# A four-stage transformer block on one core: Mixer normalisation on ScalarE as scale and shift, and a reordered joint of attention and feed-forward

## What was changed

In Mixer the normalisation of sequences 0 to 2 leaves DVE. POOL computes, beside the root, mean times root (128x8); ACT negates it and then writes r = r * rstd + shift, eight activations of 128x128, after its exponential of step 13 of the next sequence. The store of the result is asked for at step 15 in place of 14. The last sequence stays as it was.

At the joint: `normed` moves ahead of `score 1 1` in LAST (so the root on POOL comes before two additions and a scaling), `turned` moves behind `score 1 4`; the last two additions of the last pair go to DVE; the first residual stays in PSUM and is normalised from there; the weight splits 3 and 4 on DVE move behind the tokens' split; the second chunk's inputs are loaded earlier, and its projection runs between the first chunk's gates and its hidden layers instead of between the two hidden layers.

```diff
@@ LAST
-        score 0 3, score 1 0, sum -1, pv 0 1, pv 0 2, pv 0 3, invert -1, drain 0, project, score 1 1, scale -1
-        score 1 2, normed, score 1 3, pv 1 0, pv 1 1, pv 1 2, turned, score 1 4, score 1 5, pv 1 3, sum 0, invert 0
-        pv 1 4, pv 1 5, scale 0, score 1 6, score 1 7
+        score 0 3, score 1 0, sum -1, pv 0 1, pv 0 2, pv 0 3, invert -1, drain 0, project, normed, score 1 1
+        scale -1, score 1 2, score 1 3, pv 1 0, pv 1 1, pv 1 2, score 1 4, turned, score 1 5, pv 1 3, sum 0
+        invert 0, pv 1 4, pv 1 5, scale 0, score 1 6, score 1 7
...
+    def on_vector(g, c, j):
+        return isinstance(g, int) and g == ITERS - 1 and c == 1 and j >= 6
...
@@ SyncE, attention
-            for g in (ITERS - 2, ITERS - 1):
-                send(g - 1, 1)
-                send(g, 0)
+            send(ITERS - 3, 1)
+            send(ITERS - 2, 0)
+            send(ITERS - 2, 1)
+            gated.load_second(sp)
+            send(ITERS - 1, 0)
...
@@ POOL, attention
-                    if kind == "score" and at[1] > 0:
+                    if kind == "score" and at[1] > 0 and not on_vector(g, *at):
                         add(g, *at)
...
@@ DVE, attention
+            def late_add(g, c, j):
+                lo = first_lo(c, j)
+                dve.wait_ge(s_free, exp_no(g, c, j) + 1)
+                dve.wait_ge(add_done, add_no(g, c, j))
+                dve.tensor_tensor(acc[:, c, :, lo:BANK], acc[:, c, :, lo:BANK], e[:, exp_no(0, c, j) % ESLOTS, :, lo:BANK],
+                                  ALU.add).then_inc(add_done, 1)
...
+                    elif kind == "score" and on_vector(g, *at):
+                        late_add(g, *at)
...
@@ PE, gated
-                    if k == 2 * KC - 1 and not last:
+                    if k == 2 * KC - 1 and not first and not last:
                         project(i + 1)
...
             gated(0, True)
+            project(1)
             pe.wait_ge(raw_lo, len(WEIGHTS))
             body(0, True, False)
...
@@ DVE, gated
-                src = first if isinstance(i, int) and i == 0 else py
-                dve.tensor_tensor(r1[:, :, :], src[:, :, :], xt[:, :, :], ALU.add).then_inc(chain, 1)
-                moments(r1, at + 1)
+                src, dst = (first, first) if isinstance(i, int) and i == 0 else (py, r1)
+                dve.tensor_tensor(dst[:, :, :], src[:, :, :], xt[:, :, :], ALU.add).then_inc(chain, 1)
+                moments(dst, at + 1)
...
             if part == "normed":
-                normed(r1, x1n, 0)
-                weights_lo(3)
-                weights_lo(4)
+                normed(first, x1n, 0)
                 return
             if part == "turned":
                 tokens_lo(0)
+                weights_lo(3)
+                weights_lo(4)
                 return
...
@@ SyncE, Mixer
-                    if k == 14 and b > 0:
+                    if k == 15 and b > 0:
                         store(b - 1)
...
@@ POOL, Mixer
                 pool.tensor_tensor(rstd[:, :], ve[:, :], mhalf[:, :], ALU.pow).then_inc(pow_done, 1)
+                if b + 1 < BATCH:
+                    pool.wait_ge(pow_done, 2 * b + 1)
+                    pool.tensor_tensor(shift[:, :], mv[:, :, 0], rstd[:, :], ALU.mult).then_inc(pow_done, 1)
...
@@ ACT, Mixer
+            def normed(b):
+                act.wait_ge(pow_done, 2 * (b + 1))
+                act.activation(nshift[:, :], shift[:, :], ACT.Copy, scale=-1.0).then_inc(shift_ok, 1)
+                act.wait_ge(shift_ok, b + 1)
+                for t in range(NT):
+                    m = act.activation(r[:, t, :], r[:, t, :], ACT.Identity, bias=nshift[:, t:t + 1], scale=rstd[:, t:t + 1])
+                m.then_inc(y_ok, 1)
...
                     step(STEPS * b + k)
...
+                    if b > 0 and k == 13:
+                        normed(b - 1)
...
@@ DVE, Mixer
             def normed(b):
-                dve.wait_ge(pow_done, b + 1)
+                dve.wait_ge(pow_done, 2 * b + 1)
                 for t in range(NT):
                     m = dve.tensor_scalar(r[:, t, :], r[:, t, :], mv[:, t, 0:1], rstd[:, t:t + 1], ALU.subtract, ALU.mult)
                 m.then_inc(y_ok, 1)
...
                 elif k == 8:
                     moments(b)
-                elif k == 12:
-                    normed(b)
```

More of the change, by code:

```diff
@@ L799, in load_constants, with load_second @@
             sp.sem_inc(y_out, 16)
-        def sync(sp):
+        def load_second(sp):
             sp.wait_ge(wo_done, 1)
@@ L805, in sync @@
             sp.dma_start(xt[:, :, :], x_tok[1]).then_inc(given.xt_in, 16)
+        def sync(sp):
             with sp.Fori(0, CHUNKS - 2) as i:
@@ L1143, in vector @@
             norm2(CHUNKS - 1)
+        self.load_second = load_second
         self.load_constants, self.sync, self.gpsimd, self.scalar, self.tensor, self.vector = (
@@ L1467, in mixer_and_ternary @@
         rstd = sb("m_rstd", [P, NT], F32)
+        shift = sb("m_shift", [P, NT], F32)
+        nshift = sb("m_nshift", [P, NT], F32)
         mhalf = sb("m_mhalf", [P, NT], F32)
@@ L1525, in mixer_and_ternary @@
         y_ok = sem("m_y_ok")
+        shift_ok = sem("m_shift_ok")
         z_out = sem("m_z_out")
```

## The program it belongs to

```python
def _layernorm(x, axis=-1, eps=1e-05):
    m = jnp.mean(x, axis=axis, keepdims=True)
    v = jnp.var(x, axis=axis, keepdims=True)
    return (x - m) / jnp.sqrt(v + eps)
...
x = _layernorm(x + _L0_attn_ref(x, Wq, bq, Wk, bk, Wv, bv, Wo))     # 16 heads of 64, causal, softmax; out @ Wo
x = _layernorm(x + _L0_ffn_ref(x, w1, w2, h1, h2, w3))              # silu(x w1) * (x w2), gelu(h1), gelu(h2), w3
x = _layernorm(x + _L1_attn_ref(x, in_proj_w, conv_w, A_log, ...))  # h = exp(dt A) h + dt x B, y = sum of h C, 256 channels x 16 states
x = _layernorm(x + _L1_ffn_ref(x, W1, b1, W2, b2))                  # ternary weights, relu
```

## Baseline

| what | us |
|---|---|
| time, median of 3 runs | 2021.71 (2021.53 to 2022.51) |
| profiled execution, its own time | 2019.62 |
| its span | 2017.8 |
| PE, DVE, POOL, ACT busy over the span | 1860.7, 1355.8, 1296.6, 933.1 |
| stretch 1575 to 1707 (132 us, Mixer): DVE, PE, POOL, ACT busy | 130.90, 111.41, 111.06, 73.07 |
| stretch 1707 to 1838 (131 us, Mixer): DVE, PE, POOL, ACT busy | 128.03, 111.68, 107.58, 70.12 |
| Mixer, 1575 to 1970: what POOL waited for at L1671 | 44.8 for the scan, 29.0 for PE |
| ACT, one copy of 128x512 from PSUM (L1712) | 0.60 |
| joint, from 1060: longest waits of PE | 6.8 for f_x1n, 3.0 for f_al, 2.5 for a_acc |

### Profiler output for the unedited kernel

The page is one execution under the profiler, slowest core; times in us unless marked ns, Lnnn a source line. Parts: engine busy times, 40 slices in busy tenths (PEclk is TensorE's granted clock), DMA queues, the critical chain, the costliest instruction groups (busy, mean ns, idle before and its releaser), DMA issues. The chain is left out here.

```text
span 2017.8 us, 31804 instructions
## 1 busy us (share of the span) xinstructions
PE 1860.7 (92%) x10722; PEld 1122.3 (56%) x10722; DVE 1355.8 (67%) x1698; ACT 933.1 (46%) x1145; POOL 1296.6 (64%) x838
## 2 busy tenths in 40 slices
PE   7999999999999999999997999999569798988787
PEld 4555555555555555555554888887334353534346
DVE  5656666665666666666664344444389999999998
ACT  3454545454554545454544223322465646354334
POOL 4777777777768677777775222222067888878764
PEclk9999999999999999999999999999789999999899
DMA  2311010101010111111011121110334454344421
GB/s 98 114 35 53 26 52 26 52 31 47 31 47 31 47 36 42 37 41 49 29 63 57 54 84 73 52 57 5 116 114 159 148 177 146 145 153 173 159 104 63
DMA packets 50423, 152.65 MB, mean 76 GB/s; under 512 B 6466, under 2 KB 7234, under 8 KB 48964
## 3 DMA queue, kind: packets, MB, share of 16 engines
q1 hardware_dynamic: 50372, 152.01, 21.4%
HBM read 128.39 MB, written 23.59 MB: 75 GB/s over the span
## 5 line engine op out<-in xcount | busy, mean ns | idle before, releaser
L364 POOL TENSOR_TENSOR a_acc<-a_acc,a_e 128x1024 f32<-128x1024 f32 (+3 forms) x256 | 500.6, 1955 | 19.3 <-ACT a_e L433 2.6
L433 ACT ACTIVATE a_e<-a_bank 128x1024 f32<-128x1024 f32 (+3 forms) x384 | 339.1, 918 | 363.3 <-PE a_bank L504 182.4
L1671 POOL TENSOR_TENSOR m_hc<-m_hs,m_cs 128x1024 f32<-128x1024 f32 x128 | 301.5, 2369 | 132.2 <-DVE m_hs L2075 88.3
L571 PE MATMUL a_bank<-a_e,a_v 128*64 128x512 f32 (+3 forms) x1536 | 330.9, 551 | 0.2 <-ACT a_e L433 0.2
L364 POOL TENSOR_TENSOR a_acc<-a_e 128x1024 f32<-128x1024 f32 x64 | 153.6, 2400 | 260.6 <-ACT a_e L433 260.6
L651 DVE TENSOR_REDUCE a_part<-a_bank 128x2 f32<-128x1024 f32 (+3 forms) x256 | 249.8, 1018 | 63.4 <-PE a_bank L525 53.1
L2075 DVE TENSOR_TENSOR_SCAN m_hs<-m_pa,m_pb 128x1024 f32<-128x1024 f32 x120 | 274.1, 2284 | 7.9 <-issue 2.4
L651 DVE TENSOR_REDUCE a_nmc<-a_bank 128x2 f32<-128x1024 f32 x128 | 156.5, 1224 | 142.1 <-PE a_bank L525 142.0
L1929 PE MATMUL m_py<-m_hc,m_idf 128*128 128x512 f32 x512 | 245.5, 605 | 0.0
L1708 ACT ACTIVATE m_pa<-m_dt,m_av 128x1024 f32<-128x1024 f32 x120 | 135.1, 1144 | 109.6 <-DVE m_hs L2075 109.5
L833 POOL TENSOR_SCALAR f_ah<-f_act 128x512 fp32r<-128x512 f32 x96 | 68.5, 713 | 160.3 <-ACT f_act L905 138.1
(11 more groups left out here) (216 smaller groups left out, 3362.2 us busy)
## 6 DMA issues: line engine op xcount, KB each, us to landing
m_cs<-readout_rows SPq DMA_DIRECT2D x128, 512.0 KB, 3.6
a_xb<-in_xT SPq DMA_DIRECT2D x32, 512.0 KB, 4.1
attended<-a_ots SPq DMA_DIRECT2D x64, 256.0 KB, 2.0
f_ot<-attended SPq DMA_DIRECT2D x8, 2048.0 KB, 7.8
a_w<-in_wpk SPq DMA_DIRECT2D x32, 257.0 KB, 2.7
m_ex<-input_rows SPq DMA_DIRECT2D x8, 512.0 KB, 4.7
a_e<-in_xT SPq DMA_DIRECT2D x4, 512.0 KB, 8.2
f_xt<-in_x_tok SPq DMA_DIRECT2D x8, 256.0 KB, 7.7
```

What stands on the lines that cost most here:

```text
L364: pool.tensor_tensor(acc[:, c, :, lo:BANK], before[:, :, lo:BANK], e[:, slot, :, lo:BANK], ALU.add).then_inc(add_done, 1)
L433: act.activation(e[:, slot, :, lo:BANK], ps[:, at, :, lo:BANK], ACT.Exp).then_inc(s_free, 1)
L571: m = pe.matmul(po[h * DK:(h + 1) * DK, lo:BANK], v[:, slot, j, h * DK:(h + 1) * DK], e[:, exp_no(0, c, j) % ESLOTS, h, lo:BANK], start=(j ...
L1671: pool.tensor_tensor(hc[:, s % HC, :], hs[:, s % HS, :], cs[:, s % CS, :], ALU.mult).then_inc(hc_done, 1)
```

## Timing with the edit

The edit saved 1.0% of the run time.

The changed kernel takes 2001.39 us (median of 4 runs, 1998.51 to 2002.37) against 2022.06 us (median of 4, 2021.53 to 2022.51): the ratio is 0.9896 with a 95% interval of 0.9878 to 0.9913, so 20.7 us less. The profiled execution has a span of 1999.8 us against 2017.8.

What follows compares the result with a forecast made beforehand. VectorE was taken to set Mixer's pace, and GpSimd's additions to bind at the joint after the change. 2021.7 - 11.5 (Mixer) - 5.5 (joint) = 2004.7 us, range 1998 to 2012.

Steps and rivals of the forecast that it cites:

- VectorE's time in Mixer: Mixer: three normalisations leave VectorE, which sets the pace, worth 14.1 us, or 11.5 us gained after waits.
- the 2.7 put for it: Mixer, last sequence: the normalisation that stays on VectorE, eight operations of about 0.33 us, should need 2.7 us.
- the 2.5 us: Mixer: taken off the gain for VectorE then waiting for the spread of B behind the convolution, 2.5 us in all.
- The estimate for the eight activations: Mixer, on ScalarE: about 2.4 us, estimated from 0.60 us for a copy four times as wide.
- GpSimd's product: Mixer: one more small operation on GpSimd, at most the 1.67 us of the root, while it mostly waits for the scan.
- The rival story of a slower kernel: Mixer: ScalarE waits for GpSimd's root and shift, scan loses about 8 us in three sequences; 2031 us, slower chance 0.05.
- The joint: Between attention and feed-forward: with the root first, TensorE's wait before the transposes should go; 5.5 us gained.
- TensorE's wait of 6.85 us: At the joint, TensorE idle before the transposes for 6.85 us; expected to go once the root comes first.
- GpSimd's additions: At the joint: expected to bind once the wait before the transposes goes, less the two given to VectorE.
- The early projection: Second chunk's 7.30 us projection fills a 3.00 us wait, uncovers about 2.4 us between hidden layers; 0.6 at best, taken as nothing.

## Looking back

### Why the prediction was right, and where steps of it missed

The main cause of the measured outcome is that Mixer's normalisation of three sequences left VectorE, the engine that sets Mixer's pace. With that part alone the kernel took 11.7 us less (ratio 0.9944, 0.9927 to 0.9962); with the changes at the joint of attention and feed-forward alone 5.0 us less (0.9976, 0.9962 to 0.9990); with both 20.7 us less (0.9896, 0.9878 to 0.9913). The forecast was 2004.7 us, 17 us less; 2001.39 us was measured. The path was right; the joint was sized a little high, its new wait and the clock were not foreseen, and one match is partly luck.

1. *VectorE's time in Mixer.* The prediction took 14.1 us off VectorE's path, three times 4.7 us. The scans say the same: the interval between scans 11 and 12, where the normalisation stood, fell from 8.18, 8.19 and 8.05 us to 3.45, 3.45 and 3.44, 14.1 us together. (By busy time the three took 14.7 us, since the one that stays took 2.1 us and not the 2.7 put for it.) VectorE had been busy for 130.90 of 132 us there, and most of what left it came off the time.

2. *Why 4.7 us and not 2.7.* The prediction took the size from the rows and did not say where the rest came from. Eight operations of 0.33 us each took that long because the first two stood until GpSimd's running operation ended (1.08 and 2.40 us); the six behind them met no operation of GpSimd. With only half of the tiles left on VectorE those two stood as before (1.37 and 2.40 us), and the interval was 7.30 to 7.45 us, 0.73 to 0.75 less than before: half of the work gone, about a sixth of the gain. The changed kernel gained because all of it went. The Trainium skill, "SBUF — State Buffer", section "SBUF: two separate sides", says that VectorE in its two-port modes and GpSimd take a shared pair of ports of SBUF (the on-chip memory that holds the tiles) in turn, each for its whole instruction; the traces agree, the standing operations ending within 0.1 us of GpSimd's, though which mode they ran in no trace shows.

3. *What comes back.* The prediction took off 2.5 us for VectorE waiting for TensorE's spread of B behind the convolution, and wrote 11.5 us for 14.1 - 2.5, which is 11.6. That wait came: two steps later it made the interval 0.55 us longer in each of the first two sequences and not in the third, 1.1 us in all. First to last scan shortened by 11.78 us; the other 1.2 us are the net of single delays of 0.1 to 1.5 us at other steps, which sit elsewhere in every kernel run, some of them with no releaser in the trace. Their cause stays open. So the 2.5 us had the right size by luck, and half of it came for the stated reason: with the Mixer part alone the same stretch shortened by 14.55 us in the one trace taken, more than the 14.1.

4. *ScalarE's and GpSimd's new work.* The estimate for the eight activations was 2.4 us; they took 3.19 us, 0.48 us each one by one, and 0.21 us for the negation. GpSimd's product was put at 1.67 us at most and took 0.20. Neither matters: in the second sequence ScalarE finished the exponential of step 14 at 1635.01, 4.2 us before the scan of that step began. The rival story of a slower kernel, in which ScalarE waits for root and shift and holds the scan (2031 us; its terms give 2031.6), did not come about: that wait was 4.0 us over three sequences, and no scan in them waited for ScalarE.

5. *The joint.* The forecast was 5.5 us, with no sum behind it; the traces have 4.3 us from the first projection to the end of the feed-forward, 4.4 with the joint alone, and the timed runs with it alone 5.0. The size was about right and GpSimd's additions did bind, as the prediction said. But TensorE's wait of 6.85 us did not go; it moved. The transposes came 5.68 us earlier after the projection, and then TensorE stood 6.59 us ahead of the last sums (2.5 before). Of that some 1.7 us were made by the change itself: moving two weight splits of VectorE behind the tokens' split put them beside GpSimd's additions, three of which took 9.50 us. With the splits moved once more, behind the first products, the three took 7.39 us, the wait was 4.9 us, and the way from the first projection to the end of the feed-forward became 2.48 us shorter. About 1 us more went where the first of the two additions given to VectorE started beside a GpSimd operation of 1.26 us: it took 1.67 us, and 1 us is an estimate from the 0.68 us that a VectorE split of the same 128x512 takes undisturbed.

6. *The early projection.* This step missed. It was taken as nothing, 0.6 us at best: 7.30 us put into a wait of 3.00 and a gap of 2.4 opened. Those sizes were right (the gap was 2.40), but the gain over the two stretches was 1.25 us (+4.79 and -6.04). What was left out is TensorE's clock: behind the 3.00 us wait it had stood at 0.52 (1.2 of 2.4 GHz) in a stretch of 3.50 us, and with the projection in the wait it stayed at 1.00 through the hidden layer, which took 11.44 us in place of 12.98. It stayed at 1.00 there in all four traced kernels with the early projection, and fell in both without it. Some of that went back: behind the 6.59 us wait the clock stood at 0.50 until the gates were under way, and they took 7.56 us in place of 6.68. The three terms, 0.6 + 1.54 - 0.88, make up the gain.

7. *What is not from the change.* Of the 18.0 us between the two profiled spans 2.56 arose ahead of the first exponential; with the Mixer part alone, where the program is the same up to the first projection, the start was 2.6 us shorter as well. With the joint alone it was 0.2 us longer than before, and with half of the tiles back on VectorE 0.1 us shorter, so it follows neither part. The change's own share of the traces is thus about 15.4 us, 1.6 under the forecast; the timed 20.7 us have an interval of some 3.5 us to either side, and where their remainder lies was not settled.

### What to carry to other kernels

On the engine that sets the pace, look at the single durations of a group and not at its mean: here a mean of 594 ns hid, in three normalisations of four, two operations of about 1 and 2.4 us and six of 0.33, and half of such a group moved brought a sixth of the gain of the whole. When an operation is moved, look at what runs on GpSimd at its new place: the moved weight splits, from SBUF to SBUF, made three additions of GpSimd take 9.50 us in place of 7.39. A wait of TensorE that is filled can be worth more than its length where the clock had dropped behind it, as the hidden layer's 11.44 us in place of 12.98 show.

### What the runs showed that was not expected

At the joint, the normalisation that reads its rows from PSUM, where TensorE writes its results, (1071.26, four tiles in 1.37 us, 0.40 us each) ran straight through beside a GpSimd addition of 2.36 us that began at 1071.19; the one of before, from SBUF, took 3.13 us, its first tile 2.36 us and the rest 0.33. The Trainium skill, "SBUF — State Buffer", section "Who interferes with whom", has VectorE operations with at most one SBUF input and outside the two-port modes use VectorE's own ports alone; the trace agrees, with its 0.40 us beside a running GpSimd operation.

The standing goes both ways, and also for tensor-tensor operations with both inputs in SBUF. One GpSimd addition that met the split of 128x2048 (1076.86 to 1079.28) took 4.23 us in place of 2.36, and the split of 128x512 behind it 2.85 us in place of 0.68. With the splits moved behind the first products both were back, at 2.35 and 0.68 us.
